# Where in a unit GpSimd issues the four conversions of second expert matrices

## The edit

The four issues get places of their own, 0.110, 0.345, 0.580 and 0.815 of the slot, and leave the steps t 1, t 3, t 5 and t 7, which stood for GpSimd at 0.169, 0.253, 0.390 and 0.514. The issues themselves, their number and their waits are as before.

```diff
 PLACE = {
...
     ('ef',): (-1, None, None, None, 0.366),
+    ('cast', 0): (-1, None, None, None, 0.110),
+    ('cast', 1): (-1, None, None, None, 0.345),
+    ('cast', 2): (-1, None, None, None, 0.580),
+    ('cast', 3): (-1, None, None, None, 0.815),
...
             pool_ef(g, P, x[1])
             if 5 <= x[1] < 13:
                 pool_scale_wo(g, P, x[1] - 5)
+        elif x[0] == "cast":
+            if 4 * x[1] < NPC:
+                pool_cast(g, P, 4 * x[1] + x[2])
         elif x[0] == "t":
             n, k = x[1:]
-            if k % 2 == 1 and 4 * n < NPC:
-                pool_cast(g, P, 4 * n + k // 2)
             if k in (2, 6):
```

## What the kernel has to compute

```python
# layer 0, per sequence
x = layernorm(x + attn(x))      # q, k, v: projection, causal conv of 4 taps, silu; 4 heads of 256
                                # delta rule in chunks of 32, EMA of v, gated mix, RMS norm, @ Wo.T
probs = softmax(x @ choice_w.T) # 8 experts; each takes its 512 best rows of the sequence
h = silu(x[I] @ w1[e])          # 1024 -> 2048
out[I] += G * (h @ w2[e])       # 2048 -> 1024
x = layernorm(x + out)
```

## Baseline

| | |
|---|---|
| time, median of 3 runs | 1130.93 us (1129.29 to 1133.02) |
| span of the profiled execution | 1126.6 us (slowest of 8 cores; 1103.9 to 1126.6) |
| PE busy | 976.1 us (87%) |
| POOL (GpSimd) busy | 314.7 us (28%) |
| POOL L1883 (the cast's issue) x56 | 32.6 us busy, 92.7 us idle before, of which 88.2 for the stores `w<-AR` |
| DMA `AR<-w` by POOL x56, 512 KB | 7.4 us to landing |
| DMA `w<-AR` by SP x56, 512 KB | 4.2 us to landing |

### Profiler output for the unedited kernel

How to read it: one execution, slowest core, us unless ns; L and a number is a source line. 1 busy time by engine, 2 the same in 40 slices (tenths; PEclk the granted TensorE clock), 3 DMA queues, 4 the chain that set the end, 5 groups by cost and what they waited for, 6 DMA issues and landing times.

```text
span 1126.6 us, 20991 instructions; the slowest of 8 cores (1103.9 to 1126.6 us)
## 1 busy us (share of the span) xinstructions
PE 976.1 (87%) x6351; PEld 524.2 (47%) x6471; DVE 503.8 (45%) x1186; ACT 529.0 (47%) x877; POOL 314.7 (28%) x419
## 2 busy tenths in 40 slices
PE   3988979899989999989702899999999999999981
PEld 1455545556555656545402344444444444444430
DVE  3456656667666667776657222120202020202362
ACT  2566657666656766778844312222221212131351
POOL 1123334444544432222101232031303021231134
PEclk9999999999999999999955899999999999999996
DMA  9986988976887775336785999999898989893894
GB/s 249 170 158 138 158 179 168 180 178 151 155 183 168 156 160 138 123 124 235 250 291 216 276 163 208 218 213 213 172 227 159 231 153 240 145 296 94 291 347 163
DMA packets 48602, 217.95 MB, mean 193 GB/s; under 512 B 6133, under 2 KB 6133, under 8 KB 39152
## 3 DMA queue, kind: packets, MB, share of 16 engines
q0 software_dynamic: 23728, 101.46, 50.8%
q1 hardware_dynamic: 24768, 115.15, 29.5%
HBM read 219.50 MB, written 67.11 MB: 254 GB/s over the span
## 4 chain that ended last, share of the span: by engine, by line
PE 64%; DMA 17%; issue 6%; DVE 5%; POOL 3%; ACT 3%; SPq 1%; DVEq 0%; POOLq 0%; ACTq 0%; another core or an unknown queue 0%
PE ps L1390 17%; PE ps L1414 17%; PE ps L516 9%; DMA w<-AR 6%; DMA AR<-w 5%; PE ps L561 3%; PE ps L1026 3%; DMA AR<-accd 2%; PE ps L593 2%; PE ps L796 1%; PE ps L786 1%; DMA AR<-wkT 1%; PE ps L1336 1%; DMA AR<-hsT 1%; DVE AR L1232 1%
## 5 line engine op out<-in xcount | busy, mean ns | idle before, releaser
L1390 PE MATMUL ps<-AR 128*128 128x512 bf16 x1000 | 226.4, 382 | 13.0 <-ACT AR L1488 11.6
L1414 PE MATMUL ps<-AR 128*128 128x512 bf16 x969 | 216.6, 379 | 1.2
L516 PE MATMUL ps<-AR 128*128 128x512 bf16 x753 | 180.2, 382 | 1.3 <-issue 0.4
L1390 PEld LDWEIGHTS ps<-AR 128*128 128x128 bf16 x1024 | 93.3, 98 | 121.3 <-issue 15.8
L1524 ACT ACTIVATE AR<-ps 128x512 bf16<-128x512 f32 x128 | 76.1, 597 | 155.5 <-PE ps L1390 153.2
L1414 PEld LDWEIGHTS ps<-AR 128*128 128x128 bf16 x992 | 95.7, 98 | 111.3
L1488 ACT ACTIVATE AR<-ps 128x1024 bf16<-128x1024 bf16 x32 | 32.7, 1023 | 188.7 <-PE ps L1336 188.5
L516 PEld LDWEIGHTS ps<-AR 128*128 128x128 bf16 x768 | 71.8, 98 | 72.8 <-issue 2.8
L1454 DVE TENSOR_SCALAR AR<-ps,gcol 128x512 f32<-128x512 f32 x48 | 33.8, 746 | 144.7 <-PE ps L1414 144.7
L1567 POOL DMA_INDIRECT accd<-AR,idxc x24 | 38.1, 1586 | 152.6 <-DVE AR L1454 104.0
L550 DVE CAST AR<-ps 128x512 bf16<-128x512 f32 x96 | 65.8, 686 | 30.6 <-PE ps L516 30.3
(11 more groups left out here) (184 smaller groups left out, 1511.8 us busy)
## 6 DMA issues: line engine op xcount, KB each, us to landing
AR<-w POOLq DMA_DIRECT2D x56, 512.0 KB, 7.4
w<-AR SPq DMA_DIRECT2D x56, 512.0 KB, 4.2
AR<-w POOLq DMA_DIRECT2D x28, 1024.0 KB, 19.4
AR<-w SPq DMA_DIRECT2D x28, 1024.0 KB
AR<-w SPq DMA_DIRECT2D x8, 2048.0 KB, 16.0
AR<-hs SPq DMA_DIRECT2D x16, 512.0 KB, 4.9
accd<-AR SPq DMA_DIRECT2D x16, 512.0 KB, 3.4
AR<-accd SPq DMA_DIRECT2D x16, 512.0 KB, 11.1
```

The costliest lines, as they stand in the source:

```text
L516: mm = T.matmul(ps[:, 0:512], w[:, kk, 128 * (i % 2):128 * (i % 2 + 1)], g.hs_fm[b][:, 512 * kk:512 * (kk + 1)], start=(kk == 0), stop=(kk ...
L1390: mm = T.matmul(ps[:, 0:512], w1[:, kk, 128 * (m % 4):128 * (m % 4 + 1)], xe[:, KTOP * kk:KTOP * (kk + 1)], start=(kk == 0), stop=(kk == 7))
L1414: mm = T.matmul(pss[nh][:, 0:512], g.h_fm[kk][:, 128 * tm:128 * (tm + 1)], w2[:, kk % 4, 512 * nh:512 * (nh + 1)], start=(kk == 0), stop=( ...
```

## Forecast, written ahead of the run

TensorE was taken as the bound, at places waiting for GpSimd. Three swapped places, part of each hidden by slack, gave -3 to +6 us, likeliest +0.5, with no work removed: 1131.5 us, range 1126 to 1139.

## Measured

The changed kernel takes 1152.79 us (median of 4 runs, 1151.49 to 1156.03) against 1130.93 us. It is slower by 21.9 us, outside the predicted range of 1126 to 1139. All times and ratios are of runs in the faster of the two states in which such a program can run.

The account below looks back on a forecast made before the run.

Parts of the forecast that it names:

- What the change does: GpSimd's list: only swapped neighbours matter; third issue behind a diagonal build (nine units), fourth behind weight loads (units 2, 4, 8).
- Late load against freed store: Fourth cast behind weights: load lands some 10 us later, store no longer shares engines; -2 to +5 us at next cast.
- The output weights: Unit 2, fourth cast behind the output weights (23.4 us): the cast held longest may come 3 us earlier.
- Part of each hidden by GpSimd's slack: At the three swapped places, GpSimd's slack hides part of each delay; in all -3 to +6 us, likeliest +0.5.
- a late GpSimd: TensorE waits 12.2 us at four transposes for GpSimd, late because a cast was held by an earlier cast's store.
- The strongest way to be slower: Fourth cast behind weights holds next unit's second cast and norms 3 us at each of three places; TensorE waits: 1140 us.

## Looking back

### Why the prediction was wrong

The main cause of the 21.9 us: in three units (2, 4 and 8) the load of the fourth conversion was issued right behind large weight loads instead of right ahead of them. It shares GpSimd's queue with them and landed 18 to 25 us after its issue instead of 9. The buffer it fills came free 5 to 6 us later, GpSimd stood at the next conversion into it for 7 to 9 us, and the norms behind that in GpSimd's list came 6.1, 8.5 and 10.4 us later, 25 us in all. TensorE's wait for them grew by 22.8 us (median core, 7.4 to 30.1).

- **What the change does.** Right. The prediction said that GpSimd runs a list, so that the new places matter only where neighbours change, and it found both: the third issue behind a diagonal build in nine units, and the fourth behind weight loads in three. With the fourth kept ahead of the weights the kernel took 1128.87 us, a ratio to the kernel before of 1.0011 (0.999 to 1.0033), so only the exchange with the weights matters. With that exchange at the head matrices alone the kernel took 1141.39 us (1.27% more), at the output weights alone 1131.26 us (0.41% more).
- **Late load against freed store.** The step that failed first. The prediction let the load lose some 10 us and the store, no longer beside the weights, win nearly all of it back: "an estimate of -2 to +5 us at the next cast". With the rows of before these terms already make more than "about the same": 10 us for the three matrices, 8.6 for the load and 4.2 for a store (the median of all) are 22.8 us against 19.4. Measured, the time from the fourth cast's issue to the next issue into its buffer was 25.4 and 25.7 us at the head matrices instead of 19.6. The load lost 9.7 to 16.3 us and the store won only 4.8 to 10.8; the next issue into the buffer came 5.2, 5.8 and 6.1 us later at the three places. The store beside the weights had been slowed, not stopped: it took 10.9 us beside the head matrices and 6.0 without them, while the load waited for all that was queued ahead. The Trainium skill, page "DMA: Bandwidth & Descriptors", section "Queues, rings and completion order", says that a DMA engine takes turns between the queue rows that have work, packet by packet. This case's trace agrees at the head matrices: before the change the store, issued by SyncE while the matrices stood on GpSimd's queue, landed 0.7 to 2.6 us ahead of the last matrix in unit 4 on all cores, and ahead of it on seven of eight in unit 8. Beside the output weights it landed 16.9 us after its issue and 1.6 to 2.4 us behind them, so that place shows less of it. The Trainium skill, same page, section "Two DMAs through the same engine are not ordered", says that descriptors within one queue of a DMA engine start in order. The trace agrees: in the changed kernel weights and cast landed in the order of their issue, the cast last at 18 to 25 us.
- **The output weights.** The prediction hoped that the cast held longest there, the next unit's first, would come 3 us earlier. It came 1.2 us earlier (44.2 instead of 45.4 us after the norms of unit 2), to no use, since the other buffer's cast, behind the late load, was now the one that held the norms.
- **"Part of each hidden by GpSimd's slack".** The larger failure. There was almost none. Before the change the norms behind each of the three places already started 0.61 us after the start of the last cast's issue (median core), directly behind it. On the slowest core this issue stands 0.61 us ahead of the norms at 218.29 us:

```profile
217.68 0.59 POOL L1883 DMA_DIRECT2D AR<-w  x1 [1.31 <-DMA w<-AR]
```

So the conversions' round trip set the norms, and the delay passed on in full. Behind the head matrices it even grew: the third cast of the next unit, no longer held itself, now followed 5.4 us behind the second instead of 10.2, its load ran beside the second's store, which took 7.6 us instead of 3.6 to 3.8, and the next round trip, from one issue into the buffer to the next, took 14.8 and 14.7 us instead of 12.3. (That the load slowed the store is read from the traces; it was not tried apart.) The prediction named the held cast and the norms behind it, took this for a late GpSimd and did not ask how much room was left.
- **The strongest way to be slower.** The right mechanism: the fourth cast behind the weights holds the next unit's second cast and so the norms, and TensorE waits for all of it. It was priced at 3 us for each place; the runs showed 6 to 10. So the 1140 us stood at 1152.79, and the range up to 1139 was too narrow for a mechanism that the text itself had named.
- **That the wait counts through GpSimd's order and not through the transfers** was shown by moving the second issue behind the copy and the fourth behind the norms: in the three units the late conversion landed 3 to 5 us later still, and the kernel took 1126.41 us, a ratio to the kernel before of 0.9978 (0.9962 to 0.9994).

What stays open: the parts, run alone, sum to about 1.8% of the 2.1%, with intervals that could hold the rest. The places also delay the norms more together than alone, 6.1, 8.5 and 10.4 us against 3.9 (from 32.5 to 36.4) at the output weights alone and 6.9 and 6.9 at the head matrices alone; why was not tried apart.

### What to carry to other kernels

An engine that issues double-buffered background transfers waits in order: put each issue behind the small work that the bottleneck needs, so that a late transfer holds nothing that matters. Never queue a transfer whose completion gates such an issue behind a bulk load that has time. When a profile shows critical work starting right after a held issue, it has hardly any slack, and what is added to that transfer's round trip reaches the kernel nearly in full: here 25.0 us at the norms made 21.9 us of time.

### What was unexpected of the hardware

Loading an eighth of a matrix's columns left the number of packets the same (48602 in the execution) and only made them smaller; a load queued behind three such 64 KB loads still took 14.1 and 11.4 us, against 18.4 and 17.7 behind whole ones and 8.6 and 8.4 ahead of them.

A wait of TensorE can also cost a little after it ends. Windows of the changed kernel (stretch in us, length, busy us and instructions of PE, PEld, DVE, ACT and POOL, granted clock, DMA share, GB/s):

```profile
222.00:229.00 7.00, 6.76 (x55) 4.42 (x56) 2.91 (x6) 5.42 (x14) 3.74 (x3) 1.00 0.80 97
229.00:240.00 11.00, 0.51 (x5) 0.11 (x3) 1.91 (x7) 0.35 (x1) 4.91 (x9) 0.70 0.73 171
240.00:244.00 4.00, 4.00 (x24) 2.52 (x24) 2.23 (x4) 1.34 (x3) 0.90 (x2) 0.55 0.69 145
244.00:248.00 4.00, 4.00 (x32) 2.40 (x30) 3.23 (x6) 2.37 (x6) 0.53 (x1) 1.00 0.94 143
```

TensorE was busy for 0.51 of 11 us while it waited, and in the 4 us after that its granted clock was 0.55, near the lower of its two levels (1.2 of 2.4 GHz); then 1.00 again. At 0.55 those 4 us hold 2.2 us of work at the full clock, so by this estimate the wait cost some 1.8 us more than its length.
